# Cross attention's prologue as an order of its own on each engine, and the biases of Q and K spread by TensorE

### What is the reference?

```python
x = x + xattn(layernorm(x), ctx, mask)      # x: 128 x 32 x 256, ctx: 128 x 257 x 256, mask: 32 x 257
x = x + attn(layernorm(x))                  # self attention with rotation, 32 heads
x = x + ffn(layernorm(x))                   # gated, with 8 low-rank experts, 2 of them chosen

def xattn(h, c, mask):                      # 16 query heads, 4 key heads, 128 columns each
    q = rmsnorm((h @ Wq + bq).split_heads()) * qn_w
    k = rmsnorm((c @ Wk + bk).split_heads()) * kn_w
    v = (c @ Wv + bv).split_heads()
    p = softmax(q @ k.T / sqrt(128) + mask)
    return (p @ v).join_heads() @ Wo
```

### What does the change do?

The loops begin at tile 0, step 1. What the loops did before that is now a function `prologue()` on ScalarE, VectorE, GpSimd and TensorE, each with an order of its own. The biases of Q and K are loaded as single rows, and TensorE spreads them over 128 partitions by ten matmuls with a row of ones, 256 columns each, into the banks of the sums and scores; ScalarE copies them out. The projection of the end values (EV), their copies and their way through DRAM go from row 0 to row 1. GpSimd clears their buffer in place of VectorE. The last keys' high and low parts lie in the second of the two probability buffers. The functions that `prologue()` calls (`stats_x`, `root_k`, `high_q` and the like) hold operations that the loops had inline.

```diff
         def order_m(t, i):
             out = []
             out += ["K1"] if has(row(t, i)) else []
-            out += ["EK", "EV"] if row(t, i) == 0 else []
+            out += ["EK"] if row(t, i) == 0 else ["EV"] if row(t, i) == 1 else []
             out += ["V0"] if has(row(t, i)) else []
             out += ["V1"] if has(row(t, i)) else []
...
+        b_row = qT[0:1].rearrange("p l k b g s -> p (l k b g s)").bitcast(F32)
+        k_row = k_b[0:1].rearrange("p c n -> p (c n)")
+        ones = k_row[:, XKV * XD:XKV * XD + P]
+        wide = [bank_o[:].rearrange("p k n -> p (k n)"), bank_s[0][:], bank_s[1][:]]
+        b_fill, b_read = sem("b_fill"), sem("b_read")
+        Q_SPREADS = XH * XD // 256
+        SPREADS = Q_SPREADS + XKV * XD // 256
+        source = lambda n: b_row[:, 256 * n:256 * (n + 1)] if n < Q_SPREADS else k_row[:, 256 * (n - Q_SPREADS):256 * (n - Q_SPREADS + 1)]
+        target = lambda n: w["bq"][:, 256 * n:256 * (n + 1)] if n < Q_SPREADS else w["bk"][:, 256 * (n - Q_SPREADS):256 * (n - Q_SPREADS + 1)]
+
...
         def _(sp):
             x_of = lambda t: io["x"].rearrange("(t p) n -> p t n", p=P)[:, t, :]
             sp.dma_start(sb_x[:, 0, :], x_of(0)).then_inc(x_in[0], 16)
+            sp.dma_start(b_row[:, 0:XH * XD], spread(io["bq"], 1)).then_inc(bias_in, 16)
+            sp.dma_start(k_row[:, 0:XKV * XD], spread(io["bk"], 1)).then_inc(bias_in, 16)
+            sp.dma_start(w["wqk"][:], spread(io["qn"])).then_inc(bias_in, 16)
+            sp.dma_start(kn, spread(io["kn"])).then_inc(bias_in, 16)
             for n in range(4):
                 stream.load(sp, n)
-            sp.dma_start(w["bq"], spread(io["bq"])).then_inc(bias_in, 16)
+            sp.dma_start(e_in, io["ctx_last"]).then_inc(e_loaded, 16)
             stream.load(sp, 4)
             sp.dma_start(c_in[0][:], io["ctx"][0]).then_inc(ctx_loaded[0], 16)
...
             stream.load(sp, 5)
-            sp.dma_start(w["wqk"][:], spread(io["qn"])).then_inc(kvb_in, 16)
-            sp.dma_start(kn, spread(io["kn"])).then_inc(kvb_in, 16)
             sp.dma_start(c_in[1][:], io["ctx"][1]).then_inc(ctx_loaded[1], 16)
-            sp.dma_start(e_in, io["ctx_last"]).then_inc(e_loaded, 16)
             sp.dma_start(bv, spread(io["bv"], rows)).then_inc(bv_in, 16)
+            for t_ in range(1, tiles):
+                sp.dma_start(sb_x[:, t_, :], x_of(t_)).then_inc(x_in[t_], 16)
             for g in range(XG):
                 sp.dma_start(w["mask"][g * S:(g + 1) * S, :], io["mask"][0]).then_inc(mask_in, 16)
-            for t_ in range(1, tiles):
-                sp.dma_start(sb_x[:, t_, :], x_of(t_)).then_inc(x_in[t_], 16)
-
+            sp.wait_ge(c_lo, 1)
+            sp.dma_start(c_in[0][:], io["ctx"][2]).then_inc(ctx_loaded[0], 16)
+            stream.load(sp, 6)
...
-                        if j == 0:
-                            sp.wait_ge(m_read, projs.emptied(0, 0, "EV"))
+                        if j == 1:
+                            sp.wait_ge(m_read, projs.emptied(0, 1, "EV"))
                             sp.dma_start(v_last, vpad[:]).then_inc(v_saved, 16)
                             sp.wait_ge(v_saved, 16)
+                            sp.dma_start(v_end[0][:], v_last[0]).then_inc(end_loaded[0], 16)
                         wait(sp, o_fill, j - 3)
...
+            pool.memset(ones, 1.0).then_inc(setup, 1)
...
+            def prologue():
+
+                pool.memset(vpad[:, 0:XKV * XR], 0.0).then_inc(cleared, 1)
+                root_x(0)
+                pool.memset(p_end[:, XKV * XR:ENDS], PS)
+                pool.wait_ge(e_hi, 1)
+                pool.tensor_tensor(e_hl[:, 1], e_in, e_hl[:, 0], ALU.subtract).then_inc(e_lo, 1)
+                weigh_q(-1, 0)
+                low_c(0)
+                weigh_q(-1, 1)
+                low_c(1)
+                root_q(-1)
+                norm_q(-1, 0)
+                root_k(0)
+                norm_q(-1, 1)
+                root_x(1)
+                pool.wait_ge(e_step, 3)
+                pool.tensor_tensor(e_r, e_ms, w["minus_half"][0:rows, 0:XKV], ALU.pow).then_inc(e_powed, 1)
+                low_c(2)
+
+            prologue()
...
+            def read_bias(n):
+
+                act.wait_ge(b_fill, n + 1)
+                act.activation(target(n), wide[n % 3][:, 0:256], ACT.Copy).then_inc(b_read, 1)
+
+            def prologue():
+
+                read_bias(0)
+                read_bias(1)
+                high_x(-1)
+                for n in range(2, Q_SPREADS):
+                    read_bias(n)
+                for n in range(4):
+                    stream.high(act, n)
+                act.wait_ge(e_loaded, 16)
+                act.activation(e_hl[:, 0], e_in, ACT.Copy).then_inc(e_hi, 1)
+                for n in range(Q_SPREADS, SPREADS):
+                    read_bias(n)
+                stream.high(act, 4)
+                high_c(0)
+                square_q(-1, 0)
+                square_q(-1, 1)
+                stream.high(act, 5)
+                high_c(1)
+                square_k(0, 0, 0)
+                square_k(0, 0, 1)
+                high_v(0, 0, 0)
+                high_v(0, 0, 1)
+                high_q(0)
+                act.wait_ge(m_fill, projs.filled(-1, 1, "Q3"))
+                high_x(0)
+                high_c(2)
+                stream.high(act, 6)
+
+            prologue()
...
+            def prologue():
+
+                stats_x(0)
+                norm_x(0)
+                low_x(-1)
+                dve.wait_ge(bias_in, 16 * 4)
+                dve.tensor_tensor(w["wqk"][:], w["wqk"][:], kn, ALU.mult).then_inc(weighed, 1)
+                stream.low(dve, 0)
+                stream.low(dve, 1)
+                dve.wait_ge(b_read, Q_SPREADS)
+                bias_q(-1, 0)
+                stream.low(dve, 2)
+                bias_q(-1, 1)
+                stream.low(dve, 3)
+                bias_q(-1, 2)
+                bias_q(-1, 3)
+                stream.low(dve, 4)
+                sum_q(-1, 0)
+                sum_q(-1, 1)
+                mean_q(-1)
+                dve.wait_ge(b_read, SPREADS)
+                bias_k(0, 0, 0)
+                bias_k(0, 0, 1)
+                stream.low(dve, 5)
+                end_keys()
+                stats_x(1)
+                low_v(0, 0, 0, 0)
+                low_v(0, 0, 0, 1)
+                norm_k(0)
+                low_q(0)
+                norm_x(1)
+                low_x(0)
+                last_keys()
+                read_last_keys()
+                stream.low(dve, 6)
+
+            prologue()
...
+            def spread_bias(n):
+
+                wait(pe, b_read, n - 2)
+                pe.matmul(wide[n % 3][:, 0:256], ones, source(n), start=True, stop=True).then_inc(b_fill, 1)
+
+            def prologue():
+
+                pe.wait_ge(setup, 5)
+                pe.wait_ge(bias_in, 16 * 4)
+                spread_bias(0)
+                spread_bias(1)
+                turn_x(-1)
+                for n in range(2, Q_SPREADS):
+                    spread_bias(n)
+                pe.wait_ge(t_read, turns.emptied(-1, 0, "X"))
+                for c in range(XKV):
+                    pe.wait_ge(stream.low_done, c + 1)
+                    project_q(-1, c)
+                for n in range(Q_SPREADS, SPREADS):
+                    spread_bias(n)
+                pe.wait_ge(stream.low_done, 5)
+                pe.wait_ge(c_lo, 1)
+                project_kv(0, 0, "K", 0)
+                project_kv(0, 0, "K", 1)
+                pe.wait_ge(e_lo, 1)
+                project_end(0, "EK")
+                pe.wait_ge(stream.low_done, 6)
+                project_kv(0, 0, "V", 0)
+                project_kv(0, 0, "V", 1)
+                for half in range(2):
+                    pe.wait_ge(q_nd, half + 1)
+                    for k in (2 * half, 2 * half + 1):
+                        turn_q(0, k)
+                turn_x(0)
+                pe.wait_ge(c_lo, 2)
+                project_kv(0, 1, "K", 0)
+                pe.wait_ge(e_step, 5)
+                turn(0, 0, "E", [e_kh[:, l, k * XD:(k + 1) * XD] for l in range(2) for k in range(XKV)], w["ident"])
+
+            prologue()
...
-                    if j == 0:
-                        pe.wait_ge(stream.low_done, 6)
-                        pe.wait_ge(e_lo, 1)
-                        for v, name in enumerate(("EK", "EV")):
-                            project(t, i, name, [(e_hl[:, a, d, :], w["Wkv"][:, b, d, v, :]) for d in range(DK) for a, b in ((0, 0), (1, 0), (0, 1))])
-
                     if has(j - 1):
                         pe.wait_ge(k_nd, j)
                         for c in range(KT):
                             turn(t, i, f"K{c}", [k_n[:, c, k * XD:(k + 1) * XD] for k in range(XKV)])
+
+                    if j == 1:
+                        project_end(1, "EV")
```

More of the change, by code:

```diff
@@ L267, in over_tiles @@
         def over_tiles(eng, tile):
-            for t in range(-1, tiles + 1):
+            for t in range(tiles + 1):
```

(42 more changed lines are left out.)

166 lines of the change are left out of this document (76 added, 90 removed).

### What did one profiled run look like?

One profiled execution on the slowest core, in us unless ns is written; L12 is line 12 of the kernel. 1 busy time (PEld: TensorE's weight loads), 2 busy tenths in 40 slices (PEclk: granted clock), 3 DMA queues, 4 the chain that ended last, 5 costly groups with the idle time before them and its releaser, 6 DMA issues. The chain is left out here.

```text
span 544.5 us, 8812 instructions; the slowest of 8 cores (534.7 to 544.5 us)
## 1 busy us (share of the span) xinstructions
PE 436.3 (80%) x3178; PEld 257.0 (47%) x3178; DVE 371.5 (68%) x680; ACT 291.8 (54%) x754; POOL 279.3 (51%) x252
## 2 busy tenths in 40 slices
PE   2464797989999899998899577579898876499994
PEld 0122353555565554655565453336555554244542
DVE  5567878887769686577865664787989993365232
ACT  3451666855737574376755412448776665235440
POOL 1283537845358741758341315777777772305540
PEclk9985998878888788888999969779989979879997
DMA  8634101122012000000000002312222120000001
GB/s 249 183 70 119 61 9 52 61 59 60 16 44 61 20 2 23 20 22 3 2 7 1 1 0 85 107 50 83 75 65 85 55 57 1 11 0 1 1 1 39
DMA packets 18487, 25.34 MB, mean 47 GB/s; under 512 B 2438, under 2 KB 13288, under 8 KB 18300
## 3 DMA queue, kind: packets, MB, share of 16 engines
q1 hardware_dynamic: 18444, 24.78, 15.9%
HBM read 22.97 MB, written 1.80 MB: 45 GB/s over the span
## 5 line engine op out<-in xcount | busy, mean ns | idle before, releaser
L781 PE MATMUL proj<-wkv_hl,c_hl 128*128 128x512 f16 x384 | 108.8, 427 | 22.5 <-DVE v_hl L556 13.4
L781 PEld LDWEIGHTS proj<-wkv_hl,c_hl 128*128 128x128 f16 x384 | 38.1, 105 | 67.7 <-issue 45.4
L378 POOL TENSOR_SCALAR k_ms<-k_ss 128x8 f32<-128x8 f32 x16 | 3.1, 196 | 98.8 <-ACT k_sq L430 98.5
L430 ACT ACTIVATE k_sq<-k_b 128x128 f16<-128x128 f32 x128 | 37.8, 303 | 7.7 <-DVE k_b L567 7.4
L441 ACT ACTIVATE late<-turn 128x512 f16<-128x512 f32 x32 | 17.5, 595 | 43.3 <-PE turn L773 43.1
L1592 POOL TENSOR_TENSOR m_h<-m_hf,m_h 128x512 f16<-128x512 f32 (+1 forms) x18 | 21.2, 1193 | 35.4 <-ACT m_h L1621 35.3
L398 POOL TENSOR_TENSOR p_f<-p_f,p_scl 128x1028 f32<-128x1028 f32 x16 | 30.4, 1900 | 16.6 <-DVE p_scl L675 16.6
L1331 PE MATMUL a_proj<-a_wqkv,nT 128*128 128x512 f16 x144 | 38.3, 406 | 0.0
L661 DVE CUSTOM_DVE_ANT_0 s_n<-score,mask_all 128x257 f32<-128x257 f32 x64 | 25.2, 424 | 17.4 <-PE score L824 17.4
L824 PE MATMUL score<-kT,qT 128*128 128x257 f16 x192 | 29.8, 297 | 9.1 <-DVE kT L562 4.3
L667 DVE TENSOR_TENSOR k_n<-k_b,k_r 128x1024 f32<-128x1024 f32 x16 | 30.1, 1881 | 7.3 <-POOL k_r L380 7.3
(11 more groups left out here) (250 smaller groups left out, 1119.3 us busy)
## 6 DMA issues: line engine op xcount, KB each, us to landing
c_in<-in_ctx SPq DMA_DIRECT2D x16, 256.0 KB, 2.9
w_stage<-in_a_Wqkv SPq DMA_DIRECT2D x6, 512.0 KB, 4.7
w_stage<-in_Wo SPq DMA_DIRECT2D x4, 512.0 KB, 5.0
w_stage<-in_a_Wo SPq DMA_DIRECT2D x4, 512.0 KB, 4.9
a_v<-v_rows SPq DMA_DIRECT2D x32, 64.0 KB, 2.0
w_stage<-in_Wq SPq DMA_DIRECT2D x3, 512.0 KB, 7.8
biases<-in_bq SPq DMA_DIRECT2D x1, 1024.0 KB, 12.0
v_rows<-a_vhl SPq DMA_DIRECT2D x16, 64.0 KB
```

Source lines behind the costliest of these rows:

```text
L430: act.activation(k_sq[:, c, k * XD:(k + 1) * XD], k_b[:, c, k * XD:(k + 1) * XD], ACT.Square, accum_out=k_ss[:, c * XKV + k:c * XKV + k + ...
L781: ins = pe.matmul(out[0:a.shape[-1], 0:b.shape[-1]], a, b, start=(n == 0), stop=(n == len(terms) - 1))
```

### How long did it take before?

| | us |
|---|---|
| median of 3 runs (lowest to highest) | 545.71 (542.83 to 546.11) |
| the profiled execution's own time | 546.25 |
| its span on the slowest core (others 534.7 to 543.3) | 544.5 |
| TensorE busy in the span | 436.3 (80%) |
| VectorE busy | 371.5 (68%) |
| ScalarE busy | 291.8 (54%) |
| GpSimd busy | 279.3 (51%) |

### What happened to the run time?

The edit cost 1.1% of the run time.

The changed kernel took 552.11 us (median of 8 runs, 547.97 to 555.57); the kernel before took 544.57 us beside it (median of 8 runs, 542.64 to 549.07). The ratio is 1.0112 with a 95% interval of 1.007 to 1.0155: slower by 1.1%, where 1.5% less had been forecast. The profiled execution took 551.21 us, with a span of 549.4 us on its slowest core, core 3.

What follows compares the result with a forecast made beforehand. No engine was taken as full from 0 to 55 us, each waiting through the written order; later rows run at TensorE's pace. 10.5 us gained, some 2.5 given back: 545.7 - 8 = 537.7 us, range 532 to 544.

Steps and rivals of the forecast that it cites:

- the ten short spreading matmuls would fit in TensorE's idle start: Prologue, TensorE: spreading both biases was expected to fit in its idle start; no time was given for it.
- Both biases as single rows let Wv land 4 us earlier: Prologue loads: without the 1 MB spread of Q's bias ahead of it, Wv should land about 4 us earlier.
- Four small loads ahead of Wq delay it by about 2 us: Start of the loads: four small loads ahead of Wq delay it about 2 us, at 0.4 to 0.6 us issue each.
- Q's projections end some 3 us earlier: Prologue: Q's projections were expected to end some 3 us earlier.
- K's two spreads: Prologue: part of the ten spreading matmuls expected to fit in TensorE's idle start, with no price of their own.
- The new order brings row 1's K bias 10.5 us forward: Prologue into row 1: K bias was to start at about 45 us in place of 55.54, 10.5 us earlier.
- K's normalization: Prologue, VectorE: K was to be normalized after V's low parts, at about 36 us; before, k_n came at 44.14.
- the queue that I added up as 9 us: VectorE from about 36 to 45 us: Q's four low parts, x, the last keys, a Wo piece, by earlier durations.
- Row 1 gives back 2.5 us for the end values: Row 1: end values, 1.70 and 0.86 us on VectorE, with projection and copies behind, give back some 2.5 us.
- The rows then run as before: Rows after row 1: unchanged, at TensorE's own pace, 28.82 of 30 us busy at a granted clock of 0.81.
- The rival that I named: Cross attention's body: clock mean 0.77, not 0.81, over some 160 us costs 8 us; slower had chance 0.05.

Runs made afterwards that it cites:

- the two kernels without spreads: Changed kernel with biases back as 128-row loads, 0.9888 of the kernel before; the same with end values also back in row 0, 0.9965.
- the new order alone: Changed kernel with biases back as 128-row loads and end values back in row 0: 0.9965 of the kernel before, 545.55 us at the median.

### Why was the prediction wrong?

The forecast was 537.7 us (532 to 544), 8 us faster; the kernel took 552.1 us against 544.6, 1.1% slower. The main cause: the spreads of Q's bias stand in front of the weights' split on ScalarE, which works in order. The first split began at 15.4 us in place of 7.1 (medians over the cores of one execution), and all that follows began late with it. Six of the eight copies lie between the copy of the first tile's transposes and the first split, 5.1 us of these 8.3. With the biases loaded over 128 rows again, which also takes away TensorE's wait for the small loads, and nothing else undone, full-clock cores (those with a mean granted clock of 0.90 or more) took 536.5 us against the changed kernel's 543.3 and 539.3 before the change. The kernel's own time was 0.9888 of before there, but from two executions only; the median of all ten was 549.2 us beside 548.1, as more cores had the lower clock in the body.

The sum can be followed by GpSimd's root of K's scale, once per row of context (medians over the cores). The start came 8.3 us late, and the new order made up 10.2 us by row 0's root, which is 1.9 us ahead of before. From there to row 1's root the changed kernel took 1.2 us more and from there to row 2's 3.4 us more, so that it is 2.7 us behind there, and from row 2 on it runs nearly as before. That is 2.7 us of the 4.0 by which full-clock cores are slower. The rest of the 7.5 us between the two medians goes with how far the slowest core stands from the others. Row 2's root came as late as 83.8 us on one core, and in the profiled execution the slowest core took 256.1 us behind row 15's root, where the median of the eight took 251.5 and cores before 245.1 to 249.9. The cause of that part stays open.

The failed step is the one that said that the ten short spreading matmuls would fit in TensorE's idle start, and put them at nothing. TensorE's time was idle indeed, but I priced the engine that does the work and not the queue in which the result is taken. It is ScalarE's place in the chain that counted: its copy waits for each spread, a spread took 0.85 us there, eight of them and the first transpose fill 7.3 to 15.5 us on the slowest core, and the first weight's split is the next instruction. The Trainium skill says in "TensorE: Matmul & The Clock Gate", section "Architectural detail: the array is 16× 32×32, not 1× 128×128", that ScalarE and VectorE take their queues strictly first in, first out. The trace agrees: three pieces of Wq, once reached, are split with no wait between them. With the same ten spreads put between the weights' splits the first split came at 9.9 us, row 2's root 5.3 us earlier, and full-clock cores took 537.2 us. That run shows that it is the place and not the work; the whole kernel took 1.0056 of the time before, no gain, and more of its cores had the lower clock in the body.

The other steps, one by one:

- "Both biases as single rows let Wv land 4 us earlier" was right and of no use. On the slowest core no bytes were moved between 20 and 31 us (0.00 DMA share in that window), so Wv was there by 20 us, but ScalarE split it at 31.48 us. And the kernel before with the spreads alone, which also loads 1.25 MB less, was no faster (1.0015 of the time before, with a first split 4.8 us later).
- "Four small loads ahead of Wq delay it by about 2 us" is about the right size for the loads, but it is not what the start was short of. With only two of the four ahead of Wq (the biases loaded over 128 rows) ScalarE had to wait for Wq's second piece on six of eight cores, until 11.1 to 13.1 us, against 8.7 to 10.0 before. The first split came at 9.4 us in place of 7.1, and what held it there was a term that was not priced: GpSimd's clearing of the end values' buffer, 5.21 us, now stands ahead of the first tile's root, and the copy of the transposes, ahead of the first split on ScalarE, came at 9.06 or 9.07 us on every core in place of 5.7 to 6.6. In the two kernels without spreads 11 of 16 cores then split with no wait for a load. I also did not see that TensorE's first work would wait for the last of the four loads. With a wait for the two bias rows alone the spreads began at 3.3 to 4.5 us, with all four at 6.5 to 10 us, and differently on each core.
- "Q's projections end some 3 us earlier" failed by the same cause: on the slowest core Q's last bias was begun at 26.8 us, against about 25.2 on the slowest core before (two that began at 24.53 and took 1.28 together).
- "K's two spreads" were not priced at all. Their copies stand ahead of Wk's split and wait 7.71 us for Q's projections; with only those two copies moved behind, the way from first split to row 0's root fell from 25.1 to 22.4 us. By row 2's root nothing of this was left to see (80.4 against 80.3 us, with a first split 1.6 us later).
- "The new order brings row 1's K bias 10.5 us forward": the direction was right, the size was not. With the new order alone row 0's root comes 7.8 us earlier, row 1's 4.5, row 2's 4.6, and full-clock cores gain 2.7 us. In all the new-order kernels it is 24.3 to 25.6 us from first split to row 0's root, if K's copies are not moved, against 35.3 before: the order saves 10 us there, of which the later start takes back 2.3 even without spreads. As far as K's normalization the forecast held: with the biases loaded over 128 rows it came at 36.7 us (median of the cores), forecast at about 36, before 44.1. The rest goes at row 1, where the queue that I added up as 9 us from there to K bias took 11.3 us in the changed kernel (43.72 to 55.05) and 12.7 us with the biases loaded over 128 rows (37.89 to 50.60).
- "Row 1 gives back 2.5 us for the end values" was a term too small: it is 3.6 us (21.0 against 17.4 us from row 1's root to row 2's). On the slowest core it is 0.68 and 0.87 us of VectorE's work and a wait of 2.14 us for ScalarE's copies ahead of it, which the sum of two durations left out. But moving it back changed nothing in total (543.5 us on full-clock cores against 543.3): row 0 then takes 3.6 us longer.
- "The rows then run as before" was right: 212.4 against 212.0 us from row 2's root to row 15's, with 213.5 to 214.5 on three cores. But the granted clock of 0.81 that stood beside it was that of two of the eight cores; the six others had 0.99 or 1.00 between 120 and 180 us.
- The rival that I named, a clock that comes down further in the body, did not happen in the changed kernel's measured runs: 4 of 64 cores had a mean clock under 0.90. It is not what made it slower.

What stays open is why more cores had the lower clock in some kernels: 31 of 80 with the biases loaded over 128 rows, 29 of 88 with the spreads between the weights, 14 of 80 with the new order alone, 10 of 80 with the end values alone back in row 0, 18 of 80 with the spreads put into the kernel before, 26 of 40 with Wk's split moved, against 31 of 248 of the kernel before. An earlier start alone doesn't explain it, since the kernel with Wk's split moved starts late. No run was made for it.

### What carries over to other kernels?

When work goes to an idle engine, ask whose queue takes the result, and what stands behind that wait: each in-order engine that touches the work has its own price, and here the idle one's was the smallest. In a prologue, let the first instructions wait only for the loads that they read, and put what is needed last (here the biases, first needed after a projection) between the steps of what is needed first. When a piece of work moves to another engine, look at what it now stands ahead of there: GpSimd's clearing, moved from VectorE, set the earliest start of the kernels without spreads. A shorter transfer gained nothing here where the engine that uses it was not waiting for it; look for the wait's releaser before the bytes are counted.

### What did the runs show of the hardware?

- A spread of one row by 128 ones, 256 columns of 32-bit values, is two matmul instructions. One came every 0.85 us between 7 and 16 us on the slowest core, with matmuls of 0.63 to 0.79 us; those of K's two, at 26.7 us behind Q's projections, took 0.37 to 0.48 us. The granted clock reads 1.00 in both stretches, so that column doesn't tell them apart; the durations do. Before the change Q's first 12 projection matmuls took 0.41 us each on the mean, the last 6 0.24, which are TensorE's levels of 1.2 and 2.4 GHz. Work put at the cold start of TensorE should be priced at the lower level.
- The granted clock in the body goes by pairs of cores in these traces. In the profiled execution of the kernel with Wk's split moved, cores 2 to 7 were at 0.81 between 120 and 180 us and cores 0 and 1 at 0.99 and 1.00; before the change only cores 6 and 7 were at 0.81. The Trainium skill, "TensorE: Matmul & The Clock Gate", section "Seeing it yourself", tells of a limiter that takes a whole die to 13/16 (0.81) once three of its cores run dense matmuls. The size agrees with these traces; that it is the whole die doesn't, and here the measurement decides.
- GpSimd's clearing of 16 x 6,144 values of 16 bits took 5.21 us; VectorE had cleared the same bytes in 2.62 us as 3,072 words of 32 bits. The Trainium skill says in "VectorE: DVE Perf Modes", section "Zero memsets can be issued as uint32 (trn2)", that a clearing costs by the element whatever its type, so that VectorE's is cheaper as 32-bit words. The trace agrees in size, with half the elements and half the time, but the engine changed too, and no run here has either form alone changed. The clearing held back the first tile's normalization (n_x at 7.96 us against 4.49). In the changed kernel the spreads took longer and mostly hid it; without them it stood ahead of the first split, at 9.4 us in place of 7.1.

```profile
2.19 5.21 POOL L397 MEMSET late<- 16x6144 f16 x1
...
7.38 0.55 POOL L380 TENSOR_TENSOR n_r<-n_r,minus_half 128x1 f32<-128x1 f32 x1
...
7.96 0.41 DVE L677 TENSOR_SCALAR n_x<-x_all,n_ag,n_r 128x256 f32<-128x256 f32 x1 [4.24 <-POOL n_r L380]
```
